# A graph-attention layer with residual and layer norm: destination scores from an SBUF table, scatters that add into a copy of x, one dense normalisation, run sums by a scan

## The chip, the cores and the metric

The kernel runs on one core of a Trainium2 chip. The time is the device time of one execution in microseconds; lower is better. The engines are named as in the profile: PE (TensorE matmuls), PEld (its weight loads), DVE (VectorE), ACT (ScalarE), POOL (GpSimd) and SP (SyncE, which here only starts transfers). Sixteen DMA engines move data between the device memory (DRAM), in which all inputs and the output lie, and SBUF.

## What is computed

```python
# x [100000,128], src/dst [50000] (edges sorted by dst), edge_attr [50000,64]
h = (x @ W_node).reshape(N, 4, 32);  e = (edge_attr @ W_edge).reshape(-1, 4, 32)
score = s_src[src] + s_dst[dst] + einsum('ehf,hf->eh', e, a_e)   # s_* = einsum of h with two parts of attn
score = where(score >= 0, score, 0.2 * score)
ex    = exp(score - segment_max(score, dst)[dst])
alpha = ex / segment_sum(ex, dst)[dst]
agg   = segment_sum(alpha[..., None] * h[src], dst)
out   = layernorm(x + agg / maximum(deg, 1), axis=-1)
```

All is float32. The 50,000 edges are sorted by destination; most of the 100,000 nodes receive no edge, and a run of edges with one destination is short but may cross the border of a tile.

## The kernel before

Edges are cut into 391 tiles of 128 edges (one edge to a partition) and the tiles into 17 groups of 23. Weights are folded first, so that one matmul of a gathered row against `w_all` (132 columns) gives the 128 columns of h and 4 source scores, and one against `w_dst` (4 columns) gives 4 destination scores.

**Gathers (POOL, L368).** For each tile POOL starts two indirect DMAs, one for the 128 source rows of x (`xs`) and one for the 128 destination rows (`xd`).

**Projection (PE, ACT).** For two tiles at a time (`turn_in`, `turn_edges`, `project`), PE transposes the rows (L424, L425) and the edge features (L437), ACT copies the transposes to SBUF (`xT` L576, `eT` L580), and PE multiplies them by `w_all` (L447), `w_dst` (L450) and the edge weights (L452). ACT copies h and the scores to `hb` (L586).

**Softmax (DVE, with PE transposes through the bank `stage`).** Once a group: scores are laid with heads and tiles on 115 partitions, run maxima and sums are made with `tensor_tensor_scan`, and what crosses tiles is carried in a row on one partition. `keep_busy` (L504) puts six filler transposes on PE in each step of it.

**Run sums (PE, DVE).** For each tile `spread_dst` (L461) puts the destinations of the tile along a row, `match` (DVE, L860) compares them with the column into a 128x128 matrix `same`, `add_up` multiplies the messages by it (L472) and adds the carry of the tile before (L474), which `carry` (L870) makes from the bank of the tile before. `z_times` and `z_plus` (L880, L887) divide, and add `xd`. The finished 128 rows lie in `zb` and are stored to a scratch tensor `z_dram`.

**Layer norm.** All of x goes through `xn` in 15 dense batches of 51 rows to a partition (and a rest), is normalised (`bn_stats` on DVE L916, one ACTIVATE to each row of 128 columns on ACT, L550) and written to `out`. When that is done the edges' rows come back from `z_dram` in batches of 46 tiles, are normalised the same way (L960, L550), and POOL scatters them over `out` with one indirect DMA to a tile (L387); the edges that do not end a run have an index out of bounds and are skipped. `put_now` (L894) holds the indices and waits for the scatters of the batch before the last.

Each engine has its own instruction stream, in program order, and streams are tied by semaphores. POOL has, in order, 391 pairs of gathers and then 391 scatters. A gather waits for `z_full` of the tile two groups back, a scatter for `z_norm` of its tile.

## Time and profile before

| | |
|---|---|
| median of 3 runs | 1520.49 us (1518.95 to 1521.98) |
| profiled execution | span 1515.8 us from the first to the last instruction |
| mean granted PE clock | 0.795 of full speed |
| busy: PE, DVE, ACT, POOL | 851.9, 842.9, 745.5, 1150.8 us |
| DMA | 240.7 MB moved, mean 159 GB/s |

The durations in this document come from the profiled execution. Its span is 4.7 us below the median of the runs; that difference is what lies outside the first and last instruction and run-to-run spread. "Granted clock" is the share of full speed that PE was given: 1.00 is 2.4 GHz and 0.50 is 1.2 GHz. A PE row's duration is the time to the result, and the distance between two starts is what the instruction costs in a dense stream.

### The profile page before, as it was taken

Reading aid. Unit: us, or ns where it says so; the run is one execution under the profiler, and the core shown is the slowest. Engines: PE = TensorE matmul, PEld = TensorE weight load, DVE = VectorE, ACT = ScalarE, POOL = GpSimd, SP = SyncE. Lnnn points to the kernel's source line nnn. Section 1 sums busy time; section 2 is a strip of 40 time slices with the busy share of each in tenths; the row PEclk is TensorE's granted clock in tenths of the full one; section 3 lists DMA queues with packets and bytes.
Section 4 is the critical chain, followed back from the end, with each engine's and each line's share of the span. In section 5 each row is a group of like instructions: output and inputs, shape, how many; then the busy total and the mean of one; then the engine's idle time right before and its main releaser. Section 6 shows DMA issues by size and latency. Waiting matters only on the chain.

```text
span 1515.8 us, 23879 instructions
## 1 busy us (share of the span) xinstructions
PE 851.9 (56%) x6238; PEld 794.0 (52%) x6238; DVE 842.9 (56%) x3618; ACT 745.5 (49%) x1882; POOL 1150.8 (76%) x1185
## 2 busy tenths in 40 slices
PE   3768689769778877877888788884240000000000
PEld 3758678768778777876877787783230000000000
DVE  6058588777776875876877768855352202112100
ACT  3267466566655764765756647545044043042220
POOL 6777777777777777777777777777777777777776
PEclk9999999998998998999999979978565555555555
DMA  7266846747638558377377395532433414414211
GB/s 229 73 184 228 289 101 239 252 124 252 206 133 289 136 201 287 93 248 254 115 257 218 125 275 177 153 90 80 120 105 98 119 44 120 119 42 120 79 41 38
DMA packets 196778, 240.72 MB, mean 159 GB/s; under 512 B 70656, under 2 KB 173916, under 8 KB 192630
## 3 DMA queue, kind: packets, MB, share of 16 engines
q1 hardware_dynamic: 156865, 116.99, 26.2%
q0 software_dynamic: 37536, 71.50, 15.9%
q10 hardware_dynamic: 2277, 51.20, 8.4%
q14 instruction: 75, 0.61, 0.1%
q8 instruction: 25, 0.41, 0.1%
HBM read 142.61 MB, written 102.45 MB: 162 GB/s over the span
## 4 chain that ended last, share of the span: by engine, by line
DVE 20%; POOL 19%; PE 17%; ACT 12%; DMA 12%; issue 12%; SPq 7%; POOLq 1%; DVEq 0%; ACTq 0%
ACT xn L550 10%; POOL out_dram L387 8%; DMA xd<-in_x_dram,now 6%; POOL xs L368 6%; POOL xd L368 5%; SPq L294 4%; DMA xn<-z_dram 4%; DVE st L960 3%; PE hs_ps L447 3%; DVE same L860 3%; PE hs_ps L450 2%; PE sums L474 2%; PE sums L472 2%; DVE prev L870 2%; DVE zb L880 2%
## 5 line engine op out<-in xcount | busy, mean ns | idle before, releaser
L368 POOL DMA_INDIRECT xs<-in_x_dram,now x391 | 383.8, 982 | 122.4 <-issue 102.1
L368 POOL DMA_INDIRECT xd<-in_x_dram,now x391 | 384.0, 982 | 119.1 <-issue 115.8
L550 ACT ACTIVATE xn<-xn,nbias,rstd 128x128 f32<-128x128 f32 (+1 forms) x1176 | 463.8, 483 | 19.8 <-DVE nbias L679 19.8
L387 POOL DMA_INDIRECT out_dram<-xn,put_now x391 | 381.6, 976 | 119.1 <-issue 88.9
L474 PE MATMUL sums<-prev,same 128*128 128x128 f32 x782 | 176.8, 311 | 92.4 <-DVE prev L870 92.4
L870 DVE TENSOR_TENSOR prev<-sums,fac 128x128 f32<-128x128 f32 x391 | 110.6, 283 | 201.1 <-PE sums L474 182.1
L916 DVE BATCH_NORM_STATS2 st<-xn 128x6 f32<-128x128 f32 x903 | 192.1, 280 | 25.6 <-DMA xn<-z_dram 13.4
L576 ACT ACTIVATE xT<-turned 128x512 f32<-128x512 f32 x204 | 118.1, 579 | 170.9 <-PE turned L425 162.6
L474 PEld LDWEIGHTS sums<-prev,same 128*128 128x128 f32 x782 | 131.6, 211 | 111.2 <-DVE prev L870 110.5
L472 PE MATMUL sums<-hb,same 128*128 128x128 f32 x782 | 168.7, 301 | 0.1
L424 PE MATMUL turned<-ident,xs 128*128 128x128 f32 x391 | 114.9, 315 | 90.9 <-issue 75.3
L860 DVE TENSOR_TENSOR same<-dst_ps,dst_now 128x256 f32<-128x256 f32 x391 | 162.4, 415 | 1.6 <-PE dst_ps L461 0.2
L546 ACT ACTIVATE st_std<-st_var,eps_t 128x51 f32<-128x51 f32 (+3 forms) x25 | 8.3, 334 | 312.3 <-DVE st_var L673 312.1
L504 PE MATMUL turned<-ident 128*128 128x128 f32 x1122 | 161.3, 283 | 0.0
L586 ACT ACTIVATE hb<-hs_ps 128x264 f32<-128x264 f32 x204 | 78.5, 385 | 154.9 <-PE hs_ps L452 152.4
L447 PE MATMUL hs_ps<-w_all,xT 128*128 128x132 f32 x782 | 146.1, 315 | 7.0 <-ACT eT L580 7.0
L504 PEld LDWEIGHTS turned<-ident 128*128 128x128 f32 x1122 | 133.9, 147 | 1.1
L472 PEld LDWEIGHTS sums<-hb,same 128*128 128x128 f32 x782 | 131.8, 211 | 0.9 <-DVE same L860 0.3
L447 PEld LDWEIGHTS hs_ps<-w_all,xT 128*128 128x128 f32 x782 | 124.4, 224 | 9.3 <-ACT xT L576 7.8
L450 PEld LDWEIGHTS hs_ps<-w_dst,xT 128*128 128x128 f32 x782 | 123.1, 222 | 0.0
L424 PEld LDWEIGHTS turned<-ident,xs 128*128 128x128 f32 x391 | 72.1, 184 | 95.7 <-issue 83.3
L461 PE MATMUL dst_ps<-ident,dst_now 128*128 128x128 f32 x391 | 119.3, 305 | 1.2 <-DVE same L860 1.2
(137 smaller groups left out, 1345.8 us busy)
## 6 DMA issues: line engine op xcount, KB each, us to landing
xn<-in_x_dram SPq DMA_DIRECT2D x15, 3264.0 KB
out_dram<-xn ACTq DMA_DIRECT2D x15, 3264.0 KB, 13.1
z_dram<-zb SPq DMA_DIRECT2D x17, 1472.0 KB
xn<-z_dram SPq DMA_DIRECT2D x25, 768.0 KB, 8.2
ef<-in_edge_attr_dram SPq DMA_DIRECT2D x16, 736.0 KB
xs<-in_x_dram,now POOLq DMA_INDIRECT x391, 2.9
xd<-in_x_dram,now POOLq DMA_INDIRECT x391, 2.8
out_dram<-xn,put_now POOLq DMA_INDIRECT x391
```

Source lines behind the costliest of these rows:

```text
L368: nc.gpsimd.indirect_dma_start(rows[par][:, t, :], None, x, bass.IndirectOffsetOnAxis(ap=now[par][:, k, t:t + 1], axis=0)).then_inc(got[pa ...
L387: nc.gpsimd.indirect_dma_start(out, bass.IndirectOffsetOnAxis(ap=put_now[par][:, t:t + 1], axis=0), xn[par][:, t, :], None, bounds_check=N ...
L424: pe.transpose(turned[b][:, u * P:(u + 1) * P], xs[par][:, t, :], ident[:])
L447: pe.matmul(hs_ps[b][:, u * HW:(u + 1) * HW], xT[b][:, u * P:(u + 1) * P], w_all[:], start=(u == 0), stop=False, skip_group_check=True)
L450: pe.matmul(hs_ps[b][:, u * HW + D:(u + 1) * HW], xT[b][:, (2 + u) * P:(3 + u) * P], w_dst[:], start=False, stop=False, skip_group_check=True)
L472: pe.matmul(sums[b][:, 0:D], same[b][:, 0, :], hb[par][:, t, 0:D], start=True, stop=False)
L474: pe.matmul(sums[b][:, 0:D], same[b][:, 1, :], prev[b][:], start=False, stop=True).then_inc(sum_full, 1)
L504: pe.transpose(turned[0][:, 0:P], ident[:], ident[:])
L550: return act.activation(row, row, ACT.Identity, scale=rstd[0:parts, r:r + 1], bias=nbias[0:parts, r:r + 1])
L860: dve.tensor_tensor(same[b][:], dst_ps[:, 0:P].unsqueeze(1).to_broadcast([P, 2, P]), dst_now[par][:, t, :].unsqueeze(2) .to_broadcast([P, ...
L870: dve.tensor_tensor(prev[b][:].rearrange("p (h f) -> p h f", h=H), sums[1 - b][:, 0:D].rearrange("p (h f) -> p h f", h=H), fac[par][:, 0:H ...
L916: ins = dve.bn_stats(st[:, r, :], xn[par][:, r, :])
```

## The change

Nearly all of the kernel is rewritten. It now has three parts one after another on PE, ACT and DVE.

**1. A table of destination scores for all nodes.** x is loaded in 49 chunks of 16 tiles of 128 nodes (`load_x`). For each four tiles ("quad") PE transposes them (`q_turn`), ACT copies the 128x512 bank (`q_copy`), PE multiplies by `w_dst` with 4 columns (`q_dot`), and once a chunk ACT copies the scores into the SBUF table `q_all`. Beside it, DVE and PE prepare index columns (`early_steps`), POOL gathers the source rows of the first 208 tiles into `ring`, and ACT starts ten DRAM-to-DRAM copies of 10,000 rows of x into `y`, one every third chunk from chunk 18 on.

**2. Edges**, in 13 groups of 32 tiles. There is one gather to a tile, not two. A destination's score is looked up: `spread` puts the low 7 bits of the destinations along a row, `hot` (DVE) makes a one-hot matrix of them, `look_up` multiplies it by eight neighbouring columns of the table at an offset read into a register, and `pick` chooses one of the eight. 97 extra look-ups, for tiles that span more than eight columns, and those of group 0 come first (65 pairs of tiles before the main loop). The weights of the softmax are already divided by the run's sum. Run sums: `expand` transposes a message tile and the row of "same run as the edge before" flags, `copy_decay` (ACT) brings the flags to SBUF, one `tensor_tensor_scan` over 256 columns (`scan`, DVE) adds along the edges for two tiles, `back` transposes the result, and `copy_z` (ACT) scales it by 1/degree into `ring`. POOL adds each tile into `y` with an indirect DMA with `compute_op=add`; edges that do not end a run go to a row of their own past the nodes. In each of the 16 slots of a round, three groups are under way: projection of group i, softmax of i-1, run sums of i-2. The destination gather, `match`, `carry`, `keep_busy`, `z_dram` and the skipped indices are gone.

**3. One dense normalisation** of `y` into `out`, in 25 chunks of 32 rows to a partition through three buffers; DVE makes the statistics and normalises 7 of 32 rows, ACT 25. A chunk is loaded once the scatters that touch it have landed.

The core of the diff (removed lines in part only):

```diff
-                    for k, rows in enumerate((xs, xd)):
...
+            for c in range(3, NQ):
+                load_x(c)
...
+            def gather(t):
+                nc.gpsimd.indirect_dma_start(
+                    ring[:, t % R, :], None, x,
+                    bass.IndirectOffsetOnAxis(ap=src_col[:, t:t + 1], axis=0)).then_inc(got[t % R // 4], 16)
...
+            pool.wait_ge(y_done, 16 * 10)
+            for j in range(NZB):
+                for t in range(j * PB, min(j * PB + PB, ET)):
+                    pool.wait_ge(z_full, t + 1)
                     nc.gpsimd.indirect_dma_start(
+                        y, bass.IndirectOffsetOnAxis(ap=put_col[:, t:t + 1], axis=0), ring[:, t % R, :], None,
+                        compute_op=ALU.add).then_inc(put_done[j % 2], 16)
+                if j >= 1:
+                    pool.wait_ge(put_done[(j - 1) % 2], 16 * PB * ((j - 1) // 2 + 1))
+                    pool.sem_inc(landed, 1)
+                    for t in range(R + (j - 1) * PB, min(R + j * PB, ET)):
+                        gather(t)
...
+            for c in range(NQ):
+                for m in range(q_quads(c)):
+                    q_turn(c, m)
+                    if last is None:
+                        pe.wait_ge(w_ready, 1)
+                    else:
+                        q_dot(*last)
+                    last = (c, m)
+                if c in early_steps:
+                    early_steps[c]()
...
+                for u, v in enumerate(tiles):
+                    base = pe.value_load(base_row[0:1, v:v + 1], min_val=0, max_val=QP - WIN)
+                    a = (2 * place + u) * WIN * H
+                    ins = pe.matmul(look_at(o)[:, a:a + WIN * H], lo_hot[j % 2][:, u * P:(u + 1) * P],
+                                    q_all[:, bass.ds(base, WIN), :].rearrange("p k h -> p (k h)"),
+                                    start=True, stop=True)
...
+                    if s_ < NG and s in turns:
+                        softmax_turn(s_, turns[s])
+                    if b >= 0 and s + 1 < pairs_of(b):
+                        expand(b, s + 1)
+                    if a < NG and s + 1 < pairs_of(a):
+                        turn(a, s + 1)
...
+                    if a < NG and s < pairs_of(a):
+                        project(a, s)
+                    if b >= 0 and s < pairs_of(b):
+                        back(b, s)
...
+                if c >= 18 and c % 3 == 0 and (c - 18) // 3 < 10:
+                    k = (c - 18) // 3
+                    act.dma_start(y[k * piece:(k + 1) * piece, :].rearrange("(p r) f -> p r f", p=125),
+                                  x[k * piece:(k + 1) * piece, :].rearrange("(p r) f -> p r f", p=125)
+                                  ).then_inc(y_done, 16)
...
+                dve.tensor_tensor_scan(zT[b][:, 0:n * P], decay[b][:, 0:n * P], mix[b][:, 0:n * P], initial,
+                                       ALU.mult, ALU.add).then_inc(scan_full, 1)
...
+            for c in range(NL):
+                act.wait_ge(rstd_full, c + 1)
+                l_norm(c, range(LD, LD + LA))
+                if c + 1 < NL:
+                    l_std(c + 1)
+                l_norm(c, range(LD + LA, LR))
+                act.wait_ge(norm_act, (LR - LD) * (c + 1))
+                act.wait_ge(norm_dve, c + 1)
+                act.dma_start(l_view(out, c), l_buf[c % 3][0:l_parts(c)]).then_inc(l_out[c % 3], 16)
```

The blocks are, in order: POOL, PE in part 1, PE's `look_up` and one slot of its main loop, ACT in part 1, DVE's `scan`, ACT in part 3. On PE `expand` waits for `copy_z` of two pairs before; between `turn` and `project` stand `look_up` and `spread`.

## Rows read from the trace of the kernel before

**Rows 1.** The page's first lines: span, and busy time by engine.
```profile
span 1515.8 us, 23879 instructions
PE 851.9 (56%) x6238; PEld 794.0 (52%) x6238; DVE 842.9 (56%) x3618; ACT 745.5 (49%) x1882; POOL 1150.8 (76%) x1185
```
**Rows 2.** Groups of POOL: count, busy us, mean ns, idle before with releasers.
```profile
L368 POOL DMA_INDIRECT xs<-in_x_dram,now x391 | 383.8, 982 | 122.4 <-issue 102.1 <-DVE zb L887 16.8 <-DVE now L701 3.5
L387 POOL DMA_INDIRECT out_dram<-xn,put_now x391 | 381.6, 976 | 119.1 <-issue 88.9 <-ACT xn L550 30.2
```
**Rows 3.** Busy time of each engine in one stretch, with clock, DMA share, GB/s.
```profile
0.00:1050.00 1050.00, 824.45 (x6132) 772.35 (x6132) 750.46 (x3174) 627.44 (x1576) 798.74 (x823) 0.92 0.60 191
```
**Rows 4.** The chain that ended last: start us, us, what.
```profile
1254.01 9.02 DMA xn<-z_dram
1263.06 9.00 DVE st L960 x46
1274.22 17.42 ACT xn L550 x45
```
**Rows 5.** PE in order of time, granted clock 1.00: start us, us, what.
```profile
700.50 0.66 PE L447 MATMUL hs_ps<-w_all,xT 128*128 128x132 f32 x4
701.00 0.51 PE L450 MATMUL hs_ps<-w_dst,xT 128*128 128x4 f32 x4
701.36 0.37 PE L452 MATMUL hs_ps<-w_edg,eT 128*128 128x8 f32 x2
701.58 0.31 PE L424 MATMUL turned<-ident,xs 128*128 128x128 f32 x1
701.72 0.27 PE L425 MATMUL turned<-ident,xd 128*128 128x128 f32 x1
701.83 0.27 PE L424 MATMUL turned<-ident,xs 128*128 128x128 f32 x1
```
**Rows 6.** The same instructions of PE at granted clock 0.50.
```profile
224.65 1.09 PE L447 MATMUL hs_ps<-w_all,xT 128*128 128x132 f32 x4
225.53 0.85 PE L450 MATMUL hs_ps<-w_dst,xT 128*128 128x4 f32 x4
226.24 0.57 PE L452 MATMUL hs_ps<-w_edg,eT 128*128 128x8 f32 x2
226.67 0.45 PE L424 MATMUL turned<-ident,xs 128*128 128x128 f32 x1
226.92 0.42 PE L425 MATMUL turned<-ident,xd 128*128 128x128 f32 x1
227.13 0.42 PE L424 MATMUL turned<-ident,xs 128*128 128x128 f32 x1
```
**Rows 7.** Four short stretches: PE, PEld, DVE, ACT, POOL busy; clock; DMA share; GB/s.
```profile
34.00:50.00 16.00, 15.37 (x75) 15.28 (x73) 3.60 (x19) 5.99 (x16) 12.04 (x14) 1.00 0.36 104
223.00:234.00 11.00, 11.00 (x55) 11.00 (x53) 5.15 (x24) 6.86 (x19) 8.26 (x10) 0.50 0.76 161
692.00:696.00 4.00, 2.62 (x23) 2.59 (x24) 2.97 (x14) 1.50 (x5) 3.09 (x4) 1.00 1.00 291
716.00:720.00 4.00, 0.43 (x3) 0.39 (x3) 0.85 (x5) 0.39 (x1) 3.02 (x4) 0.94 0.95 404
```
**Rows 8.** The page's line of POOL's DMA queue: packets, MB, share of 16 engines.
```profile
q0 software_dynamic: 37536, 71.50, 15.9%
```
**Rows 9.** Groups of ACT and DVE, shapes kept apart.
```profile
L550 ACT ACTIVATE xn<-xn,nbias,rstd 128x128 f32<-128x128 f32 x1156 | 456.0, 483 | 19.2 <-DVE nbias L679 19.2
L860 DVE TENSOR_TENSOR same<-dst_ps,dst_now 128x256 f32<-128x256 f32 x391 | 162.4, 415 | 1.6 <-PE dst_ps L461 0.2
L576 ACT ACTIVATE xT<-turned 128x512 f32<-128x512 f32 x187 | 111.6, 597 | 163.6 <-PE turned L425 156.3 <-ACT xn L550 2.6
L586 ACT ACTIVATE hb<-hs_ps 128x264 f32<-128x264 f32 x187 | 73.7, 394 | 137.3 <-PE hs_ps L452 134.8 <-issue 2.5
L775 DVE TENSOR_TENSOR_SCAN s_fmax<-s_neg,s_lr 115x128 f32<-115x128 f32 x17 | 7.1, 419 | 0.0
```

More of the change, by code:

```diff
@@ L398, in _ @@
+            pool.wait_ge(put_done[(NZB - 1) % 2], 16 * sum(min(PB, ET - j * PB) for j in range((NZB - 1) % 2, NZB, 2)))
+            pool.sem_inc(landed, 1)
         @block.tensor
         def _(pe):
[L401 to L410 removed]
@@ L412, in _, with early_0 @@
-            pe.wait_ge(w_ready, 1)
-            pe.matmul(sums[1][:, 0:D], zero_t[:], zero_t[:], start=True, stop=True)
-            def turn_in(i, par, uses, m):
-                k, b = i * AS + m, m % 2
-                tiles = range(2 * m, min(2 * m + 2, GT))
-                for t in tiles:
-                    pe.wait_ge(got[par][t], uses * 32 + 32)
-                if not isinstance(k, int) or k >= 2:
+            def early_0():
+                pe.wait_ge(src0_rows, 1)
+                pe.transpose(mix[0][:, 0:P], rows_f[:, 0, 0, :], ident[:]).then_inc(src0_cols, 1)
@@ new lines, in q_dot @@
+            def q_dot(c, m):
+                n = QUAD0[c] + m
+                pe.wait_ge(q_xT, n + 1)
+                if m == 0 and c >= 2:
+                    pe.wait_ge(q_out, c - 1)
+                for u, k in enumerate(range(4 * m, min(4 * m + 4, q_tiles(c)))):
+                    rows = TAIL if c * QC + k == HI - 1 else P
+                    a = k * H
+                    ins = pe.matmul(q_psum[c % 2][0:rows, a:a + H], work[:, n % 4, u * P:u * P + rows], w_dst[:],
+                                    start=True, stop=True)
+                ins.then_inc(q_mm, 1)
@@ new lines, in back @@
+            def back(g, m):
+                k = PAIR0[g] + m
+                b, n = k % 2, min(2, tiles_of(g) - 2 * m)
+                pe.wait_ge(scan_full, k + 1)
+                for u in range(n):
+                    ins = pe.transpose(mix[b][:, u * P:(u + 1) * P], zT[b][:, u * P:(u + 1) * P], ident[:])
+                ins.then_inc(back_full, 1)
+            pe.wait_ge(q_out, NQ)
+            pe.wait_ge(early_done, 1)
+            turn(0, 0)
+            spread(0)
+            for j in range(NU):
+                if j + 1 < NU:
+                    spread(j + 1)
+                look_up(j)
+                if j % 3 == 0 and j // 3 < pairs_of(0):
+                    m = j // 3
+                    if m + 1 < pairs_of(0):
+                        turn(0, m + 1)
+                    project(0, m)
@@ new lines, in _ @@
+            turn(1, 0)
+            pe.wait_ge(look_free, UO)
+            pe.wait_ge(extra_full, UPOCT)
+            for h in range(H):
+                ins = pe.transpose(stage[0:NX, h * P:(h + 1) * P], s_extra[:, 0:NX, h], ident[:])
+            ins.then_inc(extra_pe, 1)
+            pe.wait_ge(extra_act, 1)
+            for h in range(H):
+                bank = (mix[0], mix[1])[h % 2]
+                if h >= 2:
+                    pe.wait_ge(extra_done, h - 1)
+                pe.matmul(bank[:, 0:ET], extra_T[0:NX, h * P:(h + 1) * P], put_extra[:],
+                          start=True, stop=True).then_inc(add_pe, 1)
@@ L952, in _ @@
-            Chain.base, Chain.n = (NG - 1) * per + start, 0
-            round_(NG, 1, NG // 2, edges=False, nodes=False)
-            for q in range(3, NZ):
-                par, n = (NX + q) % 2, min(ZT, ET - q * ZT)
-                first_z(q, par)
-                for t in range(n):
-                    ins = dve.bn_stats(st[:, t, :], xn[par][:, t, :])
-                link(ins)
-                statistics(n)
-                scales(NX + q + 1, n)
+                    link(dve.tensor_tensor(c_den[:], stage[:, 0:1], c_fac[:], ALU.mult))
@@ new lines, in _ @@
+            dve.wait_ge(extra_done, H)
+            for i in range(1, NG + 2):
+                a, s_, b = i, i - 1, i - 2
+                slots = pairs_of(b) if i == NG + 1 else 16
+                for s in range(slots):
+                    if b >= 0 and s < pairs_of(b):
+                        scan(b, s)
+                    j = NUP + PAIR0[min(a, NG)] + s
+                    if a < NG and s < pairs_of(a):
+                        hot(j)
+                    if a < NG and (s > 0 or a > 1) and s <= pairs_of(a) and j - 1 in OCT_END:
+                        pick(oct_of(j - 1))
+                    if s_ < NG and s in steps:
+                        softmax(s_, steps[s])
+                    if b >= 0 and s % 2 == 0 and s + 2 < pairs_of(b):
+                        message(b, s // 2 + 1)
+                if s_ < NG:
+                    message(s_, 0)
```

1415 lines of the change are left out of this document (808 added, 607 removed).

## The prediction, made before the changed kernel was run

> **What bounds the kernel now.** First the page's top lines [rows 1]: POOL is busy 1150.8 of 1515.8 us, no other engine over 57%. Then the groups of POOL [rows 2]: 1173 indirect DMAs (two groups of gathers with 391 each, of which one is shown, and 391 scatters), each 0.98 us with about 0.30 us of "issue" before it, that is, with nothing waited for. 1173 x 1.28 = 1501 us: POOL's own stream fills the span from end to end, in the edge stage [rows 3] (823 in 1050 us, one per 1.28 us) and in the scatter tail alike. The reader is to see that the chain's long pieces of the tail [rows 4] (a batch is read back for 9 us, 46 statistics take 9.0 us, 45 normalisations 17.4 us) lie under POOL's scatters and cost nothing. So a change pays by taking DMAs from POOL, until PE, ACT, DVE or the DMA engines become the bound. This one takes one third away: POOL has 391 gathers and 391 scatters left, 782 x 1.28 = 1001 us, and of these 208 gathers lie under the table stage. But the other engines get three stages in series that were under POOL before.
>
> **Prices.** PE's instructions come from the distances between starts, at full clock [rows 5] and at half [rows 6]: a transpose 0.11 and 0.215 us; a float32 matmul of 132 columns (two passes, x4 is two of them) 0.25 and 0.44; one of 4 columns 0.18 and 0.355 (its weight loads set it); the edge matmul 0.22 and 0.43. ACT [rows 9]: 597 ns for 512 columns and 394 for 264, so 0.82 ns a column and about 0.18 fixed, with 0.09 of overlap; with scale and bias from SBUF 46 rows in a stream cost 17.42/45 = 0.387 us each [rows 4]. DVE: 415 ns for 256 columns from PSUM, a scan 419 ns for 128. A hop from one engine to another takes 0.03 to 0.05 us [rows 4].
>
> **Part 1, the table: 445 us.** 782 tiles, each a transpose and a 4-column matmul on PE. At half clock 782 x (0.215 + 0.355) = 446 us, at full 782 x 0.29 = 227. ACT's copy, 0.50 a quad, hides beneath either (1.16 or 2.28 us a quad). Which clock? In the dense stretch at 34 to 50 us (first line of [rows 7]) PE was busy 15.4 of 16 us and 75 matmuls took 16 us, the same pace as the 55 in 11 us at granted 0.50 in the second line, so it was at half speed although the column says 1.00. Part 1 starts from rest and so at half. The index preparation after chunks 8 to 17 puts dense transposes and 391-column matmuls in between; I let it raise the clock for six chunks (16 tiles at 0.29 instead of 0.57: -27 us) and then fall again when loads run late. To this come 12 us until the first weights have landed and 12 us of preparation on PE: 12 + 12 + 446 - 27 = 443, say 445.
> DMA in the same stage: 51.2 MB of x in 512-byte pieces at 291 GB/s (third line of [rows 7]: such pieces, share 1.00) 176 us; 51.2 MB copied at 404 GB/s (fourth line of [rows 7]: large pieces) 127 us; 208 gathers at 15.9% x 1515.8 / 1173 = 0.205 us [rows 8] 43 us; 346 us in all. It fits under 445, and is the floor if PE were fast: 12 + 346 = about 360. So part 1 lies in 360 to 470.
> The Trainium skill, page "TensorE: Matmul & The Clock Gate", Part 4, says that PE transposes do not count as PE being busy for the clock. By it the whole stage, 4-column matmuls apart, would stay at half clock, 470 instead of 445. The dense stretch with its half-speed steps agrees with it, but has other matmuls too and does not prove it.
>
> **Part 2a, the look-ups ahead: 120 us.** 65 pairs. At half clock two transposes 0.43 and two look-ups of 32 columns 0.72 (nearest row: 4 columns, as weight loads set both): 1.15 x 65 = 75. The 16 pairs of group 0 also have three transposes and a projection, 0.65 + 0.88 + 0.43 = 1.96: 31. Plus 8 us until the first edge features land and 6 for the extras: 120; at full clock about 75. `value_load` has no row. It stands behind queued PE work; I take nothing. If each of the 130 here cost as much as a whole instruction of PE, 0.36, it is +47 here and +0.7 a slot below.
>
> **Part 2b, the edges: 719 us.** One slot on PE at full clock: expand 4 transposes 0.44, turn 3 0.33, look_up 0.36 to 0.40, spread 0.22, project 0.50 + 0.22 (the second's result 0.37 after its start), back 0.22: 2.3 us. Then PE stands: the next expand waits for copy_z, and on ACT that follows copy_h, which waits for project. From back's start: the rest of project's result, copy_h 0.30 + 0.10, two copy_z of 0.29 and 0.39 (one operand from SBUF; between the plain 0.28 for 128 columns and L550's 0.48), hops: 1.1 to 1.2 us. 3.4 to 3.5 us a slot; the softmax's transposes and their waits for DVE add 0.2: 3.6. DVE: scan of 256 (between 0.42 and 0.84, taken 0.70), hot 0.33, pick 0.3, messages 0.3, softmax 0.65 on the mean: 2.3, and ACT 1.8; both fit. At half clock PE's part is 4.4 and a slot 5.4. Before, PE's clock was 0.92 on the mean of the edge stage [rows 3]; I take one slot in ten at half: 160 full slots (rounds 2 to 11) 144 x 3.6 + 16 x 5.4 = 605. Round 1 without run sums 16 x 2.4 = 38; rounds 12 to 14, mostly without projection, 4 x 3.6 + 28 x 2.2 = 76. 719.
> POOL in this stage: 391 scatters and 183 gathers at 1.28 = 735 us from round 2 on. It ends some 50 us after PE, under part 3, whose chunks need scatters only in order. A scatter that adds has no row: not under 1.28; at twice the price POOL works 391 x 2.56 + 183 x 1.28 = 1235 us from 603 us (445 + 120 + 38) on, to 1838. The nearest row is the plain scatter, 0.976 + 0.30; I take it.
>
> **Part 3, the normalisation: 330 us.** A chunk on ACT: 25 x 0.387 = 9.7, with square root and store issue 10.3. DVE: 32 statistics at 9.00/46 = 0.196 [rows 4], 6.3; sums, square root and scales 2.2 (from the first statistic at 1263.06 to ACT's start at 1274.22 are 11.2, less 9.0); 7 rows at half of L860's price or a little more, 1.4 to 1.9: about 10. DMA 4.2 MB a chunk at 404 GB/s: 10.4. If these overlapped fully 25 x 10.5 = 262. But a buffer must be loaded, measured, scaled and stored before it is loaded again: about 9 + 10 + 10 + 9 and 2 for landing = 40 us for three chunks, 13.3 each. 25 x 13 = 325 and 5 for the last store beyond what loads ahead save: 330 (270 to 370). Nothing covers it: in the old kernel this work lay under POOL.
>
> **Sum.** 445 + 120 + 719 + 330 + 8 (transitions) = 1622 of span, against 1515.8 now; with the 4.7 us between the span and the median 1627, say **1625 us**. Its own range, by the bounds above, is 1530 to 1720.
>
> **Rivals.**
> (a) *The clock rises early and stays* (ends faster). The same mechanism of the 391-column matmuls, but loads keep up: part 1 falls to its DMA floor of 360 and part 2a to 75, -130: 1495. It decides once the two together lose 107 us. For it: an upper clock held in 0.92 of the old edge stage; against it: 346 us of DMA leaves no room for a late load. The better half of part 3 (270) would bring 1435.
> (b) *The copies do not spread over the DMA engines.* They are written as 125 rows. If each ran on 5 of 16 engines, 51.2 MB at 404 x 5/16 = 126 GB/s take 405 us from chunk 18 (about 190 us) on, and the loads' 512-byte pieces on these engines stand behind 40 KB pieces; each three chunks then cost some 50 us instead of 27: +230, 1855. The Trainium skill, "DMA: Bandwidth & Descriptors", section "Why a DMA increments its semaphore by 16 and not by 1", says that a DMA takes the largest number up to 16 that divides its slowest dimension; for 125 that is 5. Whether the two flat sides keep 125 as a dimension no row shows.
> (c) *The edges run at half clock*, since keep_busy is gone and PE stands 1.1 us in each slot: 144 x 1.8 = +260, 1885.
> (d) *The adding scatter is dear* and holds part 3's last chunks: at the 2.56 above POOL ends at 1838 and the last chunk some 25 later: 1865. It decides from about 2.0 us a scatter on.
>
> **Chances.** The sum 0.37, (a) 0.25, (b) 0.18, (c) 0.12, (d) 0.08. 0.2% is about what a measurement of this kernel can tell from no change. Faster 0.25, within it 0.02, slower 0.73. The range 1450 to 1870 leaves out (c) and the outer tails of (a) and (b).
>
> **What would show it.** In the changed profile: POOL's gaps no longer "issue" alone, and its share near two thirds; PE dense up to about 450 us with 2.28 us a quad at clock 0.50 (wrong in kind if 1.2 us); the ten copies' time from issue to landing near 13 us (against (b): 40); a slot of 3.6 us with PE's expand released by ACT's copy_z; the tail of about 330 us with PE idle, 13 us a chunk and DVE's first statistic released by the load. The forecast is wrong if part 1 plus 2a end before 460 us or after 640, if a slot is not 3.3 to 4.2 us, or if the tail waits for POOL.

## The result and the profile after

The changed kernel takes 2066.92 us (median of 4 runs, 2060.74 to 2072.87) where the kernel before took 1519.72 in the same comparison: a ratio of 1.3608, 95% interval 1.3572 to 1.3644. The forecast was 1625 with a range of 1450 to 1870. The sign was right, the size was not: the profiled span is 2071.0 us, 449 more than the 1622 of the sum.

The page's first lines, which answer to [rows 1], and POOL's groups with its queue's line, which answer to [rows 2] and [rows 8]:

```profile
span 2071.0 us, 23744 instructions
PE 1370.9 (66%) x6970; PEld 1248.2 (60%) x6970; DVE 765.2 (37%) x2421; ACT 761.6 (37%) x2297; POOL 997.3 (48%) x796
...
PEclk9955555555555556767767766777765655555555
...
q0 software_dynamic: 68816, 51.30, 18.4%
...
L484 POOL DMA_INDIRECT y<-ring,put_col x391 | 617.4, 1579 | 353.1 <-ACT ring L793 251.0
L465 POOL DMA_INDIRECT ring<-in_x_dram,src_col x391 | 377.6, 966 | 401.4 <-PE turned L560 167.1
```

POOL is no longer what fills the span: it waits 251.0 us for ACT and 167.1 for PE, nearly all of it in one wait each (224.1 and 167.1 us) until the stages ahead of its own are over. PE has taken its place, 1370.9 us busy instead of 851.9, and the row of its clock shows a large part of the reason: 5 tenths from slice 3 to slice 15, and 6 to 7 through the edges, where [rows 3] had 0.92. An adding scatter costs 1579 ns, not the 976 of [rows 2].

Stretches of 50 us of the same profile (stretch, length, busy time of PE, PEld, DVE, ACT and POOL, granted clock, DMA share, GB/s), which answer to [rows 3] and [rows 7]:

```profile
50.00:100.00 50.00, 50.00 (x248) 49.71 (x248) 3.44 (x5) 12.52 (x25) 37.94 (x40) 1.00 0.57 156
300.00:350.00 50.00, 44.50 (x217) 44.42 (x218) 0.00 (x0) 11.33 (x23) 37.81 (x40) 0.50 0.94 294
450.00:500.00 50.00, 49.40 (x243) 49.31 (x243) 0.00 (x0) 12.52 (x25) 0.00 (x0) 0.50 0.82 256
1000.00:1050.00 50.00, 40.59 (x223) 36.14 (x223) 22.01 (x51) 20.33 (x74) 40.25 (x33) 0.67 0.41 64
1800.00:1850.00 50.00, 0.00 (x0) 0.00 (x0) 31.48 (x153) 37.55 (x98) 0.00 (x0) 0.50 0.80 317
2000.00:2050.00 50.00, 0.00 (x0) 0.00 (x0) 11.22 (x53) 12.74 (x33) 0.00 (x0) 0.50 0.14 57
```

The table runs at 0.50, the first line too: its 248 instructions of PE in 50 us are the pace of the lines below it. While the ten copies move (300:350), PE stands a tenth of the time. In the last line nearly everything stands.

A quad of the table in order of time (start us, us, what), beside which the forecast had taken [rows 6]:

```profile
162.52 1.09 PE L560 MATMUL turned<-ident,ef 128*128 128x128 f32 x4
163.40 1.71 PE L572 MATMUL proj<-w_dst,work 128*128 128x4 f32 x8
164.97 1.09 PE L560 MATMUL turned<-ident,ef 128*128 128x128 f32 x4
```

From start to start the four transposes take 0.88 us and the four 4-column matmuls (two passes each) 1.57, 0.39 apiece: 2.45 a quad.

The bounds of the stages come from the first and last start of four lines of PE: the table's matmul, the softmax's first transpose (one a round), the first and the last `back`:

```profile
L572 PE MATMUL proj<-w_dst,work x796: 172/354/375, 12.9 to 530.1; 128*128 128x4 f32 x199
L650 PE MATMUL stage<-ident,sc x13: 327/476/478, 710.8 to 1619.1; 128*128 128x128 f32 x13
L691 PE MATMUL mix<-ident,work x391: 272/394/477, 770.3 to 1656.4; 128*128 128x128 f32 x196
```

| Stage | forecast | measured | miss |
|---|---|---|---|
| table, 0 to 530 | 445 | 530 | +85 |
| look-ups ahead and round 1, to 770 | 120 + 38 | 240 | +82 |
| edges, rounds 2 to 14, to 1656 | 605 + 76 | 886 | +205 |
| normalisation, to 2071 | 330 | 415 | +85 |

With the 8 us of transitions, which lie in the measured stages, the misses make 457 - 8 = 449. Twelve rounds of 16 slots lie between 710.8 and 1618.9 us: 4.73 us a slot, forecast 3.6.

Two places of the order of time speak by themselves. The first is a pair of look-ups (start us, us, what, idle before it and what ended it):

```profile
600.80 0.63 PE L613 MATMUL look<-looked,work 128*128 x2 [1.91 <-DVE work L1028]
601.58 0.50 PEld L613 LDWEIGHTS look<-looked,work 128*128 128x128 f32 x2 [0.28 <-issue]
601.59 0.63 PE L613 MATMUL look<-looked,work 128*128 x2 [0.15 <-issue]
```

Between the two matmuls of one pair PE waits for nothing but "issue": the `value_load` of the second base stands there. The second place is the last chunk, 53 partitions of 16384 bytes:

```profile
1976.66 0.28 SPq L444 DMA_DIRECT2D ef<-y  x1
...
2016.44 6.28 DVE L1190 BATCH_NORM_STATS2 st<-ef 53x6 f32<-53x128 f32 x32 [35.66 <-DMA ef<-y]
...
2036.86 0.49 ACTq L885 DMA_DIRECT2D out_dram<-ef  x1
```

Its load of 0.87 MB is issued at 1976.66 and DVE waits 35.66 us for it; its store is issued at 2036.86 and the kernel ends 34 us later. Whole chunks of 128 partitions land in 8 us. While that store is all that moves, the DMA share is 0.06, which is one engine of sixteen (columns as in the stretches above):

```profile
2037.00:2071.00 34.00, 0.00 (x0) 0.00 (x0) 0.00 (x0) 0.00 (x0) 0.00 (x0) 0.50 0.06 26
```

What PE waits for ahead of `expand`, the first step of a slot, is mostly of two kinds (total us, times, longest):

```profile
PE mix L680 <- DVE ring L1137: 77.7, 61, 2.8
PE mix L680 <- ACT ring L793: 55.6, 74, 1.0
```

The second is `copy_z`, which the forecast had named. The first and larger is DVE's product of messages and weights, which the forecast had not on PE's path.

### The profile page after: what moved, and what is told of

It reads as the page before. It is cut to its first block and busy times, and to the rows that moved or that the text cites. A ratio compares the mean times of both kernels' runs of the same rounds, so it can differ in the third digit from the quotient of the medians.

```text
span 2071.0 us, 23744 instructions
## 1 busy us (share of the span) xinstructions
PE 1370.9 (66%) x6970; PEld 1248.2 (60%) x6970; DVE 765.2 (37%) x2421; ACT 761.6 (37%) x2297; POOL 997.3 (48%) x796
## 3 DMA queue, kind: packets, MB, share of 16 engines
q0 software_dynamic: 68816, 51.30, 18.4%
## 5 line engine op out<-in xcount | busy, mean ns | idle before, releaser
L484 POOL DMA_INDIRECT y<-ring,put_col x391 | 617.4, 1579 | 353.1 <-ACT ring L793 251.0
L465 POOL DMA_INDIRECT ring<-in_x_dram,src_col x391 | 377.6, 966 | 401.4 <-PE turned L560 167.1
L613 PEld LDWEIGHTS look<-looked,work 128*128 128x128 f32 x848 | 181.2, 278 | 83.5 <-issue 80.0
L613 PE MATMUL look<-looked,work 128*128 x848 | 199.2, 344 | 47.6 <-issue 30.5
L680 PE MATMUL mix<-ident,wm 128*128 128x128 f32 x391 | 106.0, 364 | 133.7 <-DVE ring L1137 77.7
L641 PE MATMUL proj<-w_all,work 128*128 128x132 f32 x782 | 184.8, 382 | 0.0
L572 PEld LDWEIGHTS proj<-w_dst,work 128*128 128x128 f32 x796 | 180.8, 332 | 0.1
L572 PEld LDWEIGHTS look<-w_dst,work 128*128 128x128 f32 x768 | 174.1, 331 | 0.0
L572 PE MATMUL proj<-w_dst,work 128*128 128x4 f32 x796 | 169.1, 335 | 0.0
L641 PEld LDWEIGHTS proj<-w_all,work 128*128 128x128 f32 x782 | 166.4, 292 | 0.0
L572 PE MATMUL look<-w_dst,work 128*128 128x4 f32 x768 | 162.6, 335 | 0.0
## 6 DMA issues: line engine op xcount, KB each, us to landing
y<-in_x_dram ACTq DMA_DIRECT2D x10, 5000.0 KB, 19.2
```

The source lines that it names most:

```text
L465: nc.gpsimd.indirect_dma_start(ring[:, t % R, :], None, x, bass.IndirectOffsetOnAxis(ap=src_col[:, t:t + 1], axis=0)).then_inc(got[t % R / ...
L484: nc.gpsimd.indirect_dma_start(y, bass.IndirectOffsetOnAxis(ap=put_col[:, t:t + 1], axis=0), ring[:, t % R, :], None, compute_op=ALU.add). ...
L572: ins = pe.matmul(q_psum[c % 2][0:rows, a:a + H], work[:, n % 4, u * P:u * P + rows], w_dst[:], start=True, stop=True)
L613: ins = pe.matmul(look_at(o)[:, a:a + WIN * H], lo_hot[j % 2][:, u * P:(u + 1) * P], q_all[:, bass.ds(base, WIN), :].rearrange("p k h -> p ...
L641: pe.matmul(proj[b][:, u * HW:(u + 1) * HW], xT[b][:, u * P:(u + 1) * P], w_all[:], start=(u == 0), stop=False, skip_group_check=True)
L680: pe.transpose(mix[b][:, (2 + u) * P:(3 + u) * P], wm[g % 2][:, RR + 2 * m + u:RR + 2 * m + u + 1].to_broadcast([P, P]), ident[:])
```

## The experiments

All are the changed kernel with one or more edits; each was timed beside the kernel before, at 1517 to 1519 us, and "faster by the ratio" below is a difference of ratios times that. "Table", "first back", "last back" are the bounds as above, "slot" the softmax's distance over 192, "tail" the rest of the span. e2 leaves out the reading of the base, so that its scores are wrong; e3 and c4 leave out the residual in the rows that have a sum. e10 took two different times, both given; its ratio is of the shorter, its bounds of the longer.

| Kernel | us | ratio (95%) | table | first back | last back | slot | tail |
|---|---|---|---|---|---|---|---|
| changed kernel | 2067 | 1.3608 (1.3572-1.3644) | 530 | 770 | 1656 | 4.73 | 415 |
| e1 last chunk split | 1996 | 1.3151 (1.3116-1.3186) | 517 | 757 | 1637 | 4.68 | 355 |
| e2 no value_load | 1890 | 1.2425 (1.2362-1.2489) | 526 | 713 | 1479 | 4.03 | 422 |
| e3 plain scatter | 2048 | 1.3485 (1.3448-1.3523) | 520 | 759 | 1645 | 4.71 | 403 |
| e4 copies late | 2183 | 1.4409 (1.4355-1.4462) | 496 | 892 | 1767 | 4.68 | 413 |
| e5 fill edges | 2018 | 1.3309 (1.3257-1.3361) | 522 | 763 | 1593 | 4.46 | 420 |
| e6 fill table | 2141 | 1.4110 (1.4050-1.4169) | 604 | 843 | 1727 | 4.70 | 413 |
| e7 bases early | 1928 | 1.2690 (1.2611-1.2769) | 533 | 730 | 1507 | 4.04 | 426 |
| e8 copies spread | 2041 | 1.3428 (1.3383-1.3473) | 502 | 743 | 1624 | 4.69 | 414 |
| e9 five buffers | 1934 | 1.2720 (1.2690-1.2750) | 521 | 760 | 1647 | 4.71 | 286 |
| e10 fill table, copies spread | 1951 or 2115 | 1.2854 (1.2826-1.2882) | 584 | 823 | 1704 | 4.67 | 409 |
| e11 bases, fill edges | 1867 | 1.2293 (1.2273-1.2314) | 518 | 721 | 1442 | 3.82 | 430 |
| e13 fill table by six | 1945 | 1.2760 (1.2700-1.2821) | 399 | 640 | 1534 | 4.75 | 411 |
| c2 all, five buffers | 1823 | 1.2022 (1.1984-1.2060) | 496 | 694 | 1418 | 3.81 | 398 |
| c3 all, three buffers | 1793 | 1.1836 (1.1788-1.1884) | 490 | 694 | 1415 | 3.82 | 374 |
| c4 c2, plain scatter | 1701 | 1.1223 (1.1190-1.1256) | 493 | 697 | 1422 | 3.84 | 275 |
| c5 c3, table filled | 1703 | 1.1222 (1.1191-1.1252) | 399 | 599 | 1319 | 3.79 | 374 |

**The last chunk (e1).**

```diff
-                sp.dma_start(l_buf[b][0:l_parts(c)], l_view(y, c)).then_inc(l_in[b], 16)
+                    sp.dma_start(l_buf[b][0:48], l_view(y, c)[0:48]).then_inc(l_in[b], 16)    # last chunk
+                    sp.dma_start(l_buf[b][48:53], l_view(y, c)[48:53]).then_inc(l_in[b], 16)
```

The store likewise.

> Only the last chunk of the normalisation changes (its 53 partitions are loaded and stored by two DMAs each, 48 and 5 partitions, where one DMA did each). Theory (one DMA engine): the load's 35.7 us and the store's 34 us of the profile after are 53 pieces of 16384 bytes one after another at 0.61 us; spread, each takes 5 to 10 us, so 2067 falls by 50 to 62 us, to 2005 to 2017. Rival (the last chunk waits for something else, its buffer or ACT): 2067 within 5 us.

The ratio fell by 0.0457, 69 us of 1517, a little more than expected. The tail itself is 60 us shorter (355 for 415), within the expectation; the table, whose code is the same, happened to end 13 us sooner. Kernels with this table end it at 517 to 533 us, so a difference of some 10 us there means nothing. The waits of the last load in its profile:

```profile
1954.27 0.32 SPq L448 DMA_DIRECT2D ef<-y  x1
1954.63 0.37 SPq L449 DMA_DIRECT2D ef<-y  x1
1959.19 0.34 ACTq L891 DMA_DIRECT2D out_dram<-looked  x1
1963.75 6.28 DVE L1199 BATCH_NORM_STATS2 st<-ef 53x6 f32<-53x128 f32 x32 [5.36 <-DMA ef<-y]
```

5.36 us where there were 35.66, and the store ends within 8 us (issued from 1984.16 on, end of the span 1992.2) instead of 34. The same bytes by two DMAs: the shape alone made the wait, and the rival is out.

**The read of the base (e2, e7).**

```diff
-                    base = pe.value_load(base_row[0:1, v:v + 1], min_val=0, max_val=QP - WIN)
+                    base = 0                                                    # e2
...
+                base_of = bases(j)        # e7: both value_loads of the pair, ahead of spread (in the
...
+                    base_of = bases(j - 1)  #     edges: at the top of the slot, ahead of its waits)
```

> Leaves out the reading of the base from base_row: all look-ups read from table column 0, so the destination scores are wrong and all else is the same work. Theory V (value_load stalls PE, up to 0.15 to 0.36 us each): the look-ups ahead fall from 168 to 120 to 145 us and a slot from 4.73 to 4.1 to 4.4 us, together 2067 falls by 80 to 140 us, to 1930 to 1990. Theory H (the clock sets the slot; the read lies under queued matmuls): the look-ups ahead fall by 20 us at most, the slot stays within 0.1 us, total 2035 to 2067.

> The values are the same; the two value_loads of a pair are issued ahead of the slot's waits (in the look-ups ahead: ahead of the next spread) instead of each right ahead of its matmul. Leaving them out gave -174 us, of which the clock's rise (0.70 to 0.80 in the edges) is part. Theory V1 (the cost is the latency of the read, which blocks PE's sequencer, and it can be hidden under a wait): most of the 174 comes back, 1900 to 1960. Theory V2 (the cost is that a matmul's address comes from a register, or the read drains PE wherever it stands): 2040 to 2080.

Theory V, and more than its 80 to 140 us: e2 is 179 us faster by the ratio, e7, which computes the same as the changed kernel, 139. From the table's end to the first softmax e2 takes 136.7 us instead of 180.7: 44 us for the look-ups ahead, of which e7 (156.7) wins 24 back. Part of both gains is the clock, which rises from 0.70 in the edges to 0.78 in e2 and 0.79 in e7. V1 stands against V2: the read costs little where it stands ahead of a wait. Slots one by one (the distance of `project`'s last matmul from slot to slot) tell what it does in the edges. Of the slots between 850 and 1350 us the changed kernel had the most at 4.0 to 4.2 and at 5.2 to 5.4 us; e7 at 3.2 to 3.4 and again at 5.2 to 5.4. At the upper level the read cost 0.8 us a slot, at the lower nothing. The changed kernel's look-ups show both, the first pair at 1.00 and the second at 0.50:

```profile
1145.02 0.40 PE L613 MATMUL look<-looked,work 128*128 x2
1145.79 0.40 PE L613 MATMUL look<-looked,work 128*128 x2 [0.36 <-issue]
...
1161.89 0.90 PE L613 MATMUL look<-looked,work 128*128 x4
```

At the lower level, where a matmul takes longer, no idle time stands between the two, and the slot is PE's own work and a wait for `copy_z`. (In the look-ups ahead it is otherwise: there PE has waited for DVE just before and finds 0.15 us of "issue" at 0.50 too, as shown above.) Three starts of e7 at the lower level, 5.33 us apart:

```profile
1101.82 0.66 PE L683 MATMUL mix<-ident,wm 128*128 128x128 f32 x2 [0.25 <-ACT ring L800]
...
1107.16 0.66 PE L683 MATMUL mix<-ident,wm 128*128 128x128 f32 x2 [0.81 <-ACT ring L800]
...
1112.49 0.66 PE L683 MATMUL mix<-ident,wm 128*128 128x128 f32 x2 [0.81 <-ACT ring L800]
```

**The clock in the edges (e5, e11).**

```diff
+                        keep_busy(4, s + 1)      # four transposes of ident into a free bank, ahead of
                         expand(b, s + 1)
...
+                        keep_busy(2, s)          # and two ahead of
                         back(b, s)
```

> Six transposes of the identity are added on PE in each slot of rounds 2 to 14, four ahead of expand and two ahead of back, where PE waits; nothing reads them. Theory H (the slot of 4.73 us is long because PE's clock alternates between its levels, and it falls because PE waits): the granted clock of the edges rises from 0.70 to above 0.9 and a slot falls to 3.7 to 4.1 us, 100 to 170 us less, 1900 to 1970. Theory L (the slot is set by the latency chain of ACT, DVE and value_load; the clock follows): the clock rises but the slot stays within 0.15 us: 2040 to 2090. Theory B (PE's own work sets the slot): each slot grows by up to 1.2 us, up to 2280.

> e7_bases_early and e5_fill_edges together. In e7 a slot takes 3.2 to 3.5 us where the clock is at its upper level and 5.2 to 5.4 where it is at the lower, 4.05 on the mean; in e5 4.0 to 4.4 and 5.0 or more, 4.46 on the mean. Theory (two causes: the read ahead of each matmul costs 0.8 us in a slot at the upper level, the lower level costs 1.9 us a slot, each apart): the slot falls to 3.4 to 3.8, PE ends the edges at 1400 to 1460 where it now ends at 1656; but POOL's 956 us from its first scatter hold the tail, total 1860 to 1910. Rival (the fillers now lie on the path, since PE has fewer waits): slot 4.0 or more, total 1930 or more.

One stretch of the edges in the changed kernel (shown above: clock 0.67), in e5, in e7 and in e11:

```profile
1000.00:1050.00 50.00, 38.80 (x300) 33.13 (x300) 24.65 (x59) 21.65 (x79) 40.61 (x31) 0.98 0.32 42
```

```profile
1000.00:1050.00 50.00, 37.77 (x257) 34.01 (x256) 26.35 (x63) 22.98 (x86) 40.49 (x32) 0.81 0.43 64
```

```profile
1000.00:1050.00 50.00, 40.87 (x358) 37.76 (x359) 29.03 (x69) 24.96 (x92) 40.55 (x32) 1.00 0.40 64
```

The idle transposes did raise the clock, but in e5 a slot fell only to 4.46 us. Both theories missed: H's 3.7 to 4.1, because with the clock up the read of the base is what is left (the 4.1 above), and L's 0.15. e11 takes both away. From first to last `back` the edges last 886 us in the changed kernel, 830 in e5 (-56), 777 in e7 (-110) and 720 in e11 (-166 us): the two gains add up, so they are two causes. That the 110 are the read's, though the clock rose in e7 too, is seen from e5 to e11: again 110 us, at 0.93 and 0.96. The 56 are what the clock gave less what the six transposes themselves cost. The shortest of e11's slots at the upper level are 3.4 us apart:

```profile
1000.37 0.38 PE L683 MATMUL mix<-ident,wm 128*128 128x128 f32 x2
...
1003.78 0.40 PE L683 MATMUL mix<-ident,wm 128*128 128x128 f32 x2 [0.37 <-ACT ring L806]
...
1007.22 0.40 PE L683 MATMUL mix<-ident,wm 128*128 128x128 f32 x2 [0.37 <-ACT ring L806]
```

In these `expand` is released by ACT's `copy_z`, as forecast. But about as many of its slots take 4.0 to 4.2 us, and over the whole of e11 the larger wait is again for DVE's messages:

```profile
PE mix L683 <- DVE ring L1150: 57.0, 43, 2.2
PE mix L683 <- ACT ring L806: 21.1, 58, 0.4
```

**The copies and the table (e4, e8).**

```diff
-                if c >= 18 and c % 3 == 0 and (c - 18) // 3 < 10:
-                    act.dma_start(y[...], x[...]).then_inc(y_done, 16)
+            for k in range(10):                 # e4: all ten behind the table's last chunk
+                act.dma_start(y[...], x[...]).then_inc(y_done, 16)
+                if m < 10: copy_x(m)            # e8 instead: one behind each copy_h of group 0
```

> The ten copies of x are issued after the last chunk of the table instead of from chunk 18 on; they then lie under the look-ups ahead and round 1. Theory D (the copies make x's chunks late and PE waits for them): the table stage falls from 528 to 490 to 505 us, and nothing later waits, since 127 to 190 us of copies fit under 168 + 61 us: total 2030 to 2045. Theory C (PE's own half-speed steps of 2.45 us a quad set the stage, and the waits only fill what PE would wait for anyway): 2060 to 2067. Theory X (the copies now collide with the gathers that the edges need): later than 2067.

> The ten copies are issued one by one behind ACT's copy_h of group 0 in the look-ups ahead, so no copy lies in the table stage and none ahead of the first edge features. Theory: the table ends at about 497 as with all copies behind it (31 us sooner than 528), the look-ups ahead stay at 168 to 180, and the first scatter waits for the last copy 20 us at most: total 2035 to 2055. Rival (copies in the look-ups ahead delay the gathers or edge features again): above 2067.

In both the table is dense and ends 28 to 34 us sooner than in the changed kernel, 15 to 37 sooner than in the kernels with the same table (D), but in e4 the total is 122 us worse. The first edge features were issued behind the ten copies and came when these were through, one group of e4's page:

```profile
L629 PE MATMUL turned<-ident,ring 128*128 128x128 f32 x391 | 102.9, 357 | 161.8 <-DMA ef<-in_edge_attr_dram 161.8
```

I had asked whether the gathers would suffer, and not what else stands in the DMA queues. Spread out (e8), the copies cost the look-ups nothing: 240 us from table to first `back` as before, and the table's gain is kept: 27 us by the ratio.

**The clock in the table (e6, e10, e13).**

```diff
+                for _ in range(4):              # e13: 6
+                    pe.transpose(q_bank[n % 3][:, 0:P], ident[:], ident[:])
```

ahead of each quad's transposes; e10 and e13 also have e8's copies.

> Four transposes of the identity are added on PE to each of the 196 quads of the table stage; nothing reads them. Theory H: with more columns streamed the clock rises and stays, a quad costs 4 x 0.29 + 4 x 0.11 = 1.6 us and the table ends at 330 to 400 us where it now ends at 528, total 1870 to 1950. Rival W (the clock stays at 0.50 in this stage whatever transposes PE streams): a quad grows by 4 x 0.215 = 0.86 us to 3.3, the table ends at about 690, total 2220 to 2240.

> e8_copies_spread and e6_fill_table together: four idle transposes a quad, and no copy in the table stage. In e6 the clock was 1.00 up to about 200 us, fell when PE waited for x, and never rose again (table end 604 us). Theory H (the risen clock is lost by a wait for late loads, and PE at half clock cannot win it back): without copies PE does not wait, the clock stays at 1.00 for most of the stage, and the table ends at 360 to 430 us, total 1890 to 1960. Rival W (the clock falls by itself once the 391-column matmuls of the preparation are over, waits or not): the table ends at about 600 us, total 2120 to 2150.

> As e10_fill_and_copies with six idle transposes a quad instead of four. In e10's profile PE had no gap, ran at 1.00 up to about 178 us and then at 0.50 to the end of the stage (table end 584 us), and its six executions fell into two groups, 1949 to 1953 and 2112 to 2124 us. Theory H (the lower clock is what makes the stage 480 us long; with more columns between the weight-bound 4-column matmuls the upper level holds in every execution): a quad takes 4 x 0.29 + 6 x 0.11 = 1.8 us, the table ends at 380 to 410 us, all executions near 1900 to 1935. Rival W (the level is not held by such work, and the group at 1950 has another cause): quads of 4 x 0.57 + 6 x 0.22 = 3.6 us, table end 700 us, total 2230.

e6 fell between its theories: the clock was 1.00 up to about 200 us, then 0.50, table end 604. In e10 the executions fell into two groups by the clock: three of 1949 to 1953 us (mean clock 0.70) and three of 2112 to 2124 (0.63). Its profile is of the second group and answers theory H's question about waits:

```profile
150.00:170.00 20.00, 20.00 (x189) 20.00 (x188) 0.74 (x4) 7.07 (x15) 0.00 (x0) 1.00 0.55 158
170.00:190.00 20.00, 20.00 (x105) 19.42 (x105) 1.58 (x8) 3.53 (x7) 10.51 (x12) 0.58 0.44 121
190.00:210.00 20.00, 20.00 (x98) 20.00 (x99) 0.00 (x0) 3.81 (x8) 15.17 (x16) 0.50 0.45 124
```

PE is busy 20 of 20 us in all three lines, also in the one in which the clock falls, and does half as much in the last, so no wait took the clock down; that part of H is wrong. With six the level held, here in e13's table:

```profile
300.00:350.00 50.00, 50.00 (x466) 50.00 (x467) 0.00 (x0) 16.00 (x33) 16.43 (x18) 1.00 0.60 170
```

and the table, with 6 x 196 idle transposes added to it, ended at 399 us instead of 502. So the table's length hangs on the lower level. The total missed its 1900 to 1935 by 10 us (and one execution took 2006). Why four transposes a quad seem to hold the clock in one execution and not in the next (of e10's shorter executions only the mean clock is known) stays open.

**The scatter and the tail (e3, e9).**

```diff
-                        compute_op=ALU.add).then_inc(put_done[j % 2], 16)
+                        ).then_inc(put_done[j % 2], 16)     # e3
...
+        NBUF = 5        # e9: l_buf has two more stretches of the ring, c % 3 becomes c % NBUF
```

> The scatter overwrites instead of adding (the residual is left out of the rows with a sum). Both theories expect the scatter's 1.58 us to fall to 0.98 and POOL's stream by 391 x 0.60 = 235 us, from 1753 to about 1520 to 1665, so POOL ends with PE. Theory 1 (POOL is off the path in the edges, and the first eight chunks of the tail run at about the pace of their own buffer cycle, 13.8 us, anyway): total 2045 to 2067. Theory 2 (my rival d, scatters hold the tail; or a slot waits for ring places that POOL frees late): at least 60 us less, below 2007.

> As e1_last_split, and the normalisation has five buffers instead of three (two more stretches of the ring). In e1_last_split the tail took 355 us from PE's last step to the end, its last 15 chunks 13.4 to 14 us each. Theory (the cycle load, statistics, scaling, store of three buffers sets 13.5 us): from POOL's end on a chunk costs 10.5 us, ACT's own 25 rows and root, 30 to 45 us less than e1_last_split: 1950 to 1966. Rival (loads and stores together are at the DMA engines' limit, 8.4 MB a chunk at 305 GB/s is 13.7 us, so more buffers only queue): 1985 to 1996.

e3: the group's scatters take 997 ns instead of 1579, and the time falls by 19 us (the ratio by 0.0123): theory 1. The lines of its page:

```profile
q0 software_dynamic: 25024, 51.30, 8.3%
...
L484 POOL DMA_INDIRECT y<-ring,put_col x391 | 389.9, 997 | 493.7 <-ACT ring L793 409.2
```

The adding costs the DMA engines too: q0 moved 68816 packets for the same bytes, 18.4% of 2071 us against 8.3% of 2048, 211 us more of all sixteen engines. e9 gave 65 us over e1, more than the 45 expected, and its rival falls (its 13.7 us go with the 4.2 MB that a chunk moves in and out, not with 8.4): in the tail's steady part the engines moved 412 GB/s, not 305 to 317. There ACT, busy 48.3 of 50 us, and the DMA engines, share 1.03, are full together:

```profile
1750.00:1800.00 50.00, 0.00 (x0) 0.00 (x0) 44.72 (x219) 48.33 (x128) 0.00 (x0) 0.50 1.03 412
```

**All together (c2 to c5).**

> All that helped: copies spread over the look-ups ahead, bases read early, six idle transposes a slot, last chunk split, five buffers. If the gains of e1, e5, e7, e8 and e9 added up it would be 2067 - 71 - 49 - 139 - 26 - 35 = 1747. Theory: POOL becomes the bound: table 502, first scatter at about 690, its 391 x 1.88 and 183 x 1.27 us end at 1650 to 1660, then one to three chunks: 1680 to 1720. Either way it stays slower than the kernel before (1519).

> c2_all with three buffers instead of five. In c2 POOL waited 99.9 us for its own scatters to land, up to 50 us at a time, while loads and stores of the tail moved 412 GB/s, and ended at 1766 instead of 1660. Theory S (loads and stores of five buffers starve the scatters on the DMA engines, and the tail then waits for the scatters): with three buffers POOL ends at 1660 to 1690, the total is below c2's 1823 though the buffers are fewer, 1760 to 1800. Rival (the buffers helped as in e9, where POOL lay elsewhere): 1840 to 1860.

> c2_all with a scatter that overwrites (the residual is left out of the rows with a sum). In e3 the same change gave 19 us, since PE's slots of 4.7 us were slower than POOL. Theory (with faster slots POOL's adding scatters are the bound): POOL ends at 1480 to 1520 instead of 1766, the tail then runs at its own 10.5 us a chunk: 1418 + 262 to 290 = 1680 to 1710. Rival (the tail is bound by the DMA engines or ACT whatever the scatter costs): 1790 to 1823.

> c3_three_buffers with the six idle transposes a quad in the table stage as well. If e13's theory holds the table ends about 110 us sooner and everything behind it moves with it: 1650 to 1690. If the clock is not held, 1950 or more. No theory brings it below the 1518 of the kernel before.

c2 missed by 100 us. PE ended at 1418 as it should, but POOL at 1766 instead of 1660, since it waited for its scatters to land beside the loads and stores of five buffers. A wait of c2 (total, times, longest), and one of them in order of time:

```profile
POOL y L491 <- DMA y<-ring,put_col: 99.9, 10, 50.2
```

```profile
1534.73 1.57 POOL L491 DMA_INDIRECT y<-ring,put_col  x1 [0.30 <-issue]
1543.50 1.55 POOL L491 DMA_INDIRECT y<-ring,put_col  x1 [7.21 <-DMA y<-ring,put_col]
```

With three buffers (c3) that wait is gone, POOL ends at 1676, and the kernel is 28 us faster with fewer buffers (theory S). With the plain scatter (c4) it is 121 us faster than c2, in the middle of the expectation: what was worth 19 us in e3 is worth 121 once the slots are short. The adding scatters then hold the tail; how much of that is POOL's time and how much their load on the DMA engines no run separates. c5 adds e13's table and reaches 1703, 13 us over its expectation: 364 us better than the changed kernel, and still 12% behind the kernel before.

## Why the prediction was wrong

**Part 1 (445, measured 530).** The mechanism was right (PE at half clock, no wait for ACT) and three sizes were off. A quad at 0.50 takes 2.45 us where PE is dense (e4: 12.4 to 495.7 us for 196), not 2.28, since a 4-column matmul takes 0.39 and not 0.355, +33. The clock did not rise for six chunks, +27: "I let it raise the clock" was a guess, and the column at 1.00 in the first 107 us goes with half-speed durations, as I had read in [rows 7] myself. And x came late while copies moved, +28 (e8); together 88 for the 85, each good to some 10 us. I had shown that DMA's 346 us fit under 445 and stopped there; work that fits on the mean still makes single loads late. The "floor" rival (a) never came near: the mean clocks of the four executions, 0.613 to 0.617, leave no room for a fast table. (The 0.92 that it names was misread too: as a mean of levels 1.00 and 0.50 it is 0.84 of the time at the upper one.)

**Part 2a and round 1 (158, measured 240).** The failed step is "I take nothing" for `value_load`. The bound beside it, "+47 here and +0.7 a slot", was close to the measurement: 44 us here and 0.8 a slot at the upper clock. Of the remaining 38 one part is the lower clock, which round 1 was costed without, and another the reads in round 1: from the first softmax to the first `back` the changed kernel took 59.5 us at 0.51, e7 40.7 at 0.92. The rest is not explained. The bound did not enter the range either: with 47 and 160 x 0.7 the sum's 1622 is 1781, above the 1720 at which "its own range" ended, and the bounds of parts 1 and 3 taken together reach lower than its 1530, to 1477.

**Part 2b (681, measured 886).** Both levels of the slot were right: 3.6 at full clock without the read (most at 3.2 to 3.4 in e7 and at 3.4 in e11, the others longer), 5.4 at half (5.33). Wrong were the share, "one slot in ten at half", where in the edges a granted clock around 0.70 means that more than half of the time was spent at 0.50, and the read again. e5, e7 and e11 put 56 us on the clock and 110 on the read; 40 of the 205 are left in e11, whose slot is 3.82 on the mean. Its waits of 57.0 us for DVE's messages are of that size and stand in no term of the forecast, which had "both fit" for DVE and ACT; no run took them out. Taking the 0.92 of [rows 3] over to a kernel without keep_busy was the error. Rival (c), at 0.12, had the mechanism and the price of a slot, though not of the stage: the fillers of e5 gave 56 us of its 260 back. It should have had a larger chance.

**The scatter.** I took 1.28 us with its issue; 1.88 was measured. Rival (d) was said to decide from 2.0 on, and that held: e3 finds 19 us. POOL's stream took 981 us from its first scatter (772.1), and not the 956 of e11's expectation, and ended 96 us after PE, under the tail.

**Part 3 (330, measured 415).** The last chunk was costed like the others. e1 takes 60 us out of the tail by its shape alone, and the DMA share of 0.06 shows its store on one engine. The page of the Trainium skill that I cited for rival (b), "DMA: Bandwidth & Descriptors", section "Why a DMA increments its semaphore by 16 and not by 1", says that the number of engines is the largest up to 16 that divides the slowest dimension. For 53 that is 1, and the share of 0.06 agrees with it. I applied it to the copies, where 5 engines did not come true (5000 KB landed in 19.2 us, 267 GB/s, beside the loads of x, where rival (b) had 126), and not to the 53. Of the rest, 13.3 us a chunk were 13.4 to 14, by the buffer cycle, as e9 confirms.

**The clock rule.** Beside part 1 I set the Trainium skill, "TensorE: Matmul & The Clock Gate", Part 4: a transpose does not count as PE being busy in the same way. The table of the changed kernel stayed at half, as this rule would have it. But e5 adds nothing but transposes to the changed kernel, and e13 nothing but transposes to e8, and the granted clock rose from 0.67 to 0.98 (1000:1050) and from 0.50 to 1.00 (300:350). The measurement decides: here they count.

**The signs.** Right: 13 to 14 us a chunk, DVE's first statistic released by the load, no chunk of the tail long held by POOL in this kernel. Right in part: `expand` released by `copy_z` (55.6 us of waits, against 77.7 for DVE's messages). Wrong: POOL's share of two thirds (48%), 2.28 us a quad, 13 us a copy (19.2), the slot. Two of the three limits set for "the forecast is wrong" were passed, 640 us for part 1 and 2a (704) and 4.2 a slot.

## What to carry to other kernels

Give an operation that no row shows its nearest row's price and not zero, all the more if the engine's sequencer must wait for its result; here a scalar read ahead of each matmul cost 179 us, the clock's part included, and reading it one wait earlier won 139 of them back. Do not carry an engine's clock over to a kernel whose order of work, fillers included, is another: ask what the engine does in its gaps. Look at the shape of every transfer, the last one first, since a chunk of 53 partitions made the tail 60 us longer. And look up everything that an engine waits for ahead of a step, not only the wait that was expected.

## What the runs showed of the hardware

- The clock of the same program can come out either way: with four idle transposes a quad three executions took 1949 to 1953 us (mean clock 0.70) and three 2112 to 2124 (0.63). In one of the latter it fell from 1.00 to 0.50 while PE was busy 20 of 20 us.
- In the slots of the edges a scalar that PE reads right ahead of a matmul left PE idle for 0.36 us at granted clock 1.00, and not at all at 0.50.
- A store of 53 partitions of 16384 bytes by one DMA kept 0.06 of the sixteen DMA engines busy and took 34 us; by two DMAs, of 48 and 5 partitions, it took 8.
- A scatter that adds costs GpSimd 1.58 us instead of 1.00, and splits the same bytes into 2.75 times as many packets (68816 to 25024).
- Large transfers keep indirect scatters waiting: with five buffers at 412 GB/s POOL waited up to 50.2 us for a batch to land, with three buffers at about 310 GB/s 0.3 us.
